# Layer 0 of a four-layer graph stack: transpositions by 32x32 blocks on VectorE and through memory instead of on TensorE

## The edit

In groups 3 to 14 of layer 0 the transpositions `tra` and `trb` leave TensorE. VectorE transposes each 32x32 block of the tile's 1024 features in one instruction into the buffer `raw` (`turn`); one transfer stores that in device memory, and four transfers load it back with the blocks in their places (`back`). ScalarE and VectorE then split the columns straight from SBUF. Groups 0 to 2 and 15 keep the TensorE transpositions. The features are now dealt to blocks with a stride of eight, so W2's rows, gamma and beta are loaded in that order.

```diff
+        def blocks_in(t):
+            return wide[:, t, :].rearrange("p (q a k) -> p q k a", q=4, k=HB)
+        def blocks_out(t):
+            return raw[:, 2 * (t % 2):2 * (t % 2) + 2, :].rearrange("p s f -> p (s f)").rearrange(
+                "p (q k a) -> p q k a", q=4, k=HB)
+        def column_blocks(t, h):
+            return wide[:, t, :].rearrange("p (j k b) -> p k j b", j=4, k=HB)[:, h * KB:(h + 1) * KB]
...
+            def spill_blocks(g, t):
+                sp.wait_ge(s0["turn"], nb(g, t))
+                sp.dma_start(spill[t], raw[:, 2 * (t % 2):2 * (t % 2) + 2, :].rearrange("p s f -> p (s f)")
+                             ).then_inc(spilled[t % 2], 16)
+            def take_blocks(g, t):
+                sp.wait_ge(spilled[t % 2], g * 32 + 16 * (t // 2 + 1) - 96)
+                of = spill[t].rearrange("(j a) (q n) -> q a j n", j=4, q=4)
+                for q in range(4):
+                    sp.dma_start(wide[q * Q:(q + 1) * Q, t, :].rearrange("a (j n) -> a j n", j=4), of[q]
+                                 ).then_inc(turned[t], 16)
...
+                if name == "turn" and by_blocks(g):
+                    dve.wait_ge(s0["norm2"], i)
+                    if t < 2:
+                        dve.wait_ge(s0["tra_hi"], i - 2)
+                    else:
+                        dve.wait_ge(spilled[t % 2], g * 32 - 80)
+                    dve.wait_ge(s["vi_sums"], KB)
+                    V.transpose(blocks_out(t), blocks_in(t)).then_inc(s0["turn"], 1)
...
                 if name in ("tra", "trb"):
-                    act.wait_ge(s0[name], i)
                     if name == "trb":
                         act.wait_ge(s0["lina"], i)
-                    copy(col_hi[:, t, :], ps[:, t, 0, :]).then_inc(s0[name + "_hi"], 1)
+                    if by_blocks(g):
+                        wait_blocks(act, g, t)
+                        copy(as_blocks(col_hi[:, t, :]), column_blocks(t, int(name == "trb"))).then_inc(s0[name + "_hi"], 1)
```

The first mixing takes the normalised rows and the mixing matrix unsplit, in one fp32 product per 128 columns (the form that layer 1 has). So the split of the normalised rows goes, and so does the addition of the two halves of the result on VectorE; the mixing matrix is split later (`msplit`), for the second mixing alone:

```diff
                 if name == "adj0":
+                    pe.wait_ge(s0["m_full"], i)
                     pe.wait_ge(s0["d_sum"], i)
-                    if not first(g):
-                        pe.wait_ge(s["final"], i - SLOTS)
-                    pe.wait_ge(s["split_lo"], nl(0, g, t))
-                    mix_transposed(t).then_inc(s0["adj0"], 1)
+                    pe.wait_ge(s["norm"], nl(0, g, t))
+                    mix_whole(t, normed[:, t, :], adj_in[:, t, :]).then_inc(s0["adj0"], 1)
...
-                        dve.wait_ge(s0["adj0_half"], i)
-                        V.tensor_tensor(blocks(wide[:, t, 0:F]), halves(t)[1], blocks(wide[:, t, 0:F]), ALU.add
-                                        ).then_inc(s0["adj0_full"], 1)
```

```diff
+            with nc.allow_non_contiguous_dma(reason="columns of eight rows each"):
+                for a, v in ((0, gamma_c), (8, beta_c)):
+                    act.dma_start(cols[:, a:a + 8], v.rearrange("(l k) h -> h l k", k=8)).then_inc(s["cols_loaded"], 16)
```

More of the change, by code:

```diff
@@ L52, in order_hyper @@
-        ("adj0_n", 2),
+        ("lin1", 0), ("adj0", 3), ("mid", 0), ("load_n", 0), ("split_n", 0), ("msplit", 0), ("lin1", 1),
+        ("msplit", 1), ("mid", 1), ("msplit", 2), ("msplit", 3), ("adj0hi", 3), ("midnorm", 0), ("midnorm", 1),
+        ("lin1", 2), ("mid", 2), ("tra", 0), ("resid", 0), ("seedb", 0), ("lin1", 3), ("load_n", 1), ("hprep_n", 0),
+        ("tra", 1), ("hprep_n", 1), ("mid", 3), ("seedb", 1), ("split_n", 1), ("resid", 2), ("hprep_n", 2),
+        ("stats_n", 0), ("trb", 0), ("seedb", 2), ("hprep_n", 3), ("resid", 3), ("lina", 0), ("binc_n", 0),
@@ new lines, in order_hyper @@
+        ("midnorm", 2), ("stats_n", 1), ("binc_n", 1), ("lina", 1), ("midnorm", 3), ("adj_n", 0), ("seedb", 3),
+        ("load_n", 2), ("load_n", 3), ("tra", 2), ("trb", 1), ("linb", 0), ("tra", 3), ("hyp_n", 0), ("store", 0),
+        ("trb", 2), ("lina", 2), ("binc_n", 2), ("norm_n", 0), ("hyp_n", 1), ("linb", 1), ("lina", 3), ("adjb", 0),
+        ("stats_n", 2), ("adjb", 1), ("binc_n", 3), ("trb", 3), ("norm_n", 1), ("split_n", 2), ("stats_n", 3),
+        ("hyp_n", 2), ("adj0_n", 0), ("adj0hi_n", 0), ("split_n", 3), ("linb", 2), ("hyp_n", 3), ("linb", 3),
@@ L53, in order_hyper @@
+        ("resid", 1), ("adj0hi_n", 1), ("norm_n", 2), ("store", 1), ("deg_n", 0), ("adjb", 2), ("norm_n", 3),
+        ("deg_n", 1), ("store", 2), ("adj0_n", 1), ("adj0_n", 2), ("adjb", 3), ("adj0hi_n", 2), ("store", 3),
     ]
@@ L63, in order_turn @@
[L63 to L67, removed]
@@ L68, in order_turn @@
-        ("adj0hi_n", 2), ("sumsplit0_n", 0), ("split_n", 3), ("p1_n", 0), ("adj0c_n", 1), ("adj0c_n", 2),
-        ("deg_n", 1), ("q1_n", 0), ("p2_n", 0),
+        ("msplit", 0), ("adj0hi", 3), ("resid", 0), ("adj0", 3), ("msplit", 1), ("seedb", 0), ("lin1", 0),
+        ("adj0hi_n", 0), ("adj_n", 0), ("msplit", 2), ("msplit", 3), ("mid", 0), ("lin1", 1), ("load_n", 0),
+        ("midnorm", 0), ("load_n", 1), ("load_n", 2), ("mid", 1), ("back_n", 0), ("stats_n", 0), ("hprep_n", 0),
+        ("adj0hi_n", 1), ("midnorm", 1), ("store", 0), ("lin1", 2), ("tra", 0), ("hprep_n", 1), ("mid", 2),
@@ new lines, in order_turn @@
+        ("lin1", 3), ("load_n", 3), ("hprep_n", 2), ("tra", 1), ("lina", 0), ("seedb", 1), ("norm_n", 0),
+        ("midnorm", 2), ("trb", 0), ("resid", 1), ("resid", 2), ("hprep_n", 3), ("split_n", 0), ("binc_n", 0),
+        ("trb", 1), ("store", 1), ("seedb", 2), ("mid", 3), ("stats_n", 1), ("lina", 1), ("resid", 3), ("stats_n", 2),
+        ("linb", 0), ("store", 2), ("tra", 2), ("binc_n", 1), ("midnorm", 3), ("hyp_n", 0), ("binc_n", 2),
+        ("linb", 1), ("adjb", 0), ("hyp_n", 1), ("norm_n", 1), ("adj0_n", 0), ("adj0c_n", 0), ("trb", 2), ("tra", 3),
@@ new lines, in order_turn @@
+        ("lina", 2), ("adj0_n", 1), ("binc_n", 3), ("split_n", 1), ("turn_n", 0), ("seedb", 3), ("store", 3),
+        ("sums0_n", 0), ("adjb", 1), ("p1_n", 0), ("norm_n", 2), ("back_n", 1), ("lina", 3), ("deg_n", 0),
+        ("stats_n", 3), ("trb", 3), ("hyp_n", 2), ("sumsplit0_n", 0), ("adj0c_n", 1), ("split_n", 2), ("q1_n", 0),
[3 rows of a table added]
+        ("p4_n", 0), ("mid_n", 0), ("mid_n", 1), ("adj0c_n", 3), ("linb", 3), ("adjb", 2), ("deg_n", 1),
+        ("midnorm_n", 0), ("split_n", 3), ("midnorm_n", 1), ("adjb", 3),
@@ new lines, in order_seven @@
+        ("seedb", 1), ("p1", 1), ("p2", 1), ("p6", 1), ("msplit", 2), ("load_n", 1), ("s5", 1), ("p5", 1),
+        ("msplit", 3), ("c11", 1), ("split_n", 0), ("adj0hi", 3), ("resid", 1), ("tra", 1), ("c22", 1), ("c12", 1),
+        ("stats_n", 0), ("p7", 1), ("mid", 2), ("relu0", 2), ("hprep_n", 0), ("trb", 0), ("p3", 1), ("hprep_n", 1),
+        ("lina", 0), ("p4", 1), ("midnorm", 2), ("relu0", 3), ("c21", 1), ("hprep_n", 2), ("seedb", 2), ("turn", 2),
+        ("hprep_n", 3), ("binc_n", 0), ("trb", 1), ("stats_n", 1), ("split_n", 1), ("norm_n", 0), ("binc_n", 1),
@@ new lines, in order_seven @@
+        ("lina", 1), ("mid", 3), ("linb", 0), ("norm_n", 1), ("adj0hi_n", 0), ("hyp_n", 0), ("linb", 1), ("back", 2),
+        ("store", 0), ("hyp_n", 1), ("adj0_n", 0), ("tra", 2), ("midnorm", 3), ("adjb", 0), ("adj0c_n", 0),
+        ("deg_n", 0), ("turn", 3), ("adj0_n", 1), ("seedb", 3), ("adjb", 1), ("back", 3), ("sums0_n", 0),
+        ("sumsplit0_n", 0), ("binc_n", 2), ("lina", 2), ("q1_n", 0), ("p1_n", 0), ("binc_n", 3), ("p2_n", 0),
+        ("resid", 2), ("adj0c_n", 1), ("c11_n", 0), ("p6_n", 0), ("p5_n", 0), ("s5_n", 0), ("trb", 2), ("load_n", 2),
@@ new lines, in order_seven @@
+        ("load_n", 3), ("c22_n", 0), ("tra", 3), ("resid", 3), ("p7_n", 0), ("c12_n", 0), ("store", 1),
+        ("relu0_n", 0), ("adj0hi_n", 1), ("p3_n", 0), ("c21_n", 0), ("p4_n", 0), ("stats_n", 2), ("mid_n", 0),
+        ("split_n", 2), ("lina", 3), ("stats_n", 3), ("hyp_n", 2), ("trb", 3), ("mid_n", 1), ("relu0_n", 1),
+        ("turn_n", 0), ("midnorm_n", 0), ("linb", 2), ("hyp_n", 3), ("norm_n", 2), ("midnorm_n", 1), ("turn_n", 1),
+        ("back_n", 0), ("split_n", 3), ("adj0hi_n", 2), ("norm_n", 3), ("linb", 3), ("adj0_n", 2), ("adjb", 2),
@@ L90, in order_seven @@
+        ("adj0c_n", 2), ("deg_n", 1), ("adj0_n", 3), ("adjb", 3), ("sumsplit0_n", 1), ("store", 2), ("back_n", 1),
+        ("store", 3), ("adj0c_n", 3), ("sums0_n", 1),
     ]
@@ L138, in last_hyper @@
     return [
[4 rows of a table removed]
[L143 to L151, removed]
+        ("resid", 0), ("load_n", 0), ("load_n", 1), ("q1", 1), ("tra", 0), ("p1", 1), ("p2", 1), ("tra", 1),
+        ("p6", 1), ("c11", 1), ("msplit", 0), ("p5", 1), ("s5", 1), ("msplit", 1), ("load_n", 2), ("p7", 1),
+        ("p3", 1), ("seedb", 0), ("resid", 1), ("c22", 1), ("c12", 1), ("p4", 1), ("seedb", 1), ("resid", 2),
+        ("c21", 1), ("adj_n", 0), ("load_n", 3), ("mid", 2), ("adj0hi", 3), ("stats_n", 0), ("msplit", 2),
+        ("relu0", 2), ("relu0", 3), ("store", 0), ("mid", 3), ("msplit", 3), ("seedb", 2), ("trb", 0), ("midnorm", 2),
```

(152 more changed lines are left out.)

85 lines of the change are left out of this document (30 added, 55 removed), and 12 rows, old and new, of the table LEAK.

## The computation

```python
def hypergraph_conv(x, adj, W, b):
    N, C, _ = adj.shape
    H = (adj != 0).astype(x.dtype)
    w = adj.reshape(N, -1)[:, :C]
    xw = jnp.einsum('ncd,hd->nch', x, W)
    Dn = jnp.einsum('nce,ne->nc', H, w)
    Dn = jnp.where(Dn > 0, 1.0 / Dn, 0.0)
    Be = H.sum(axis=1)
    Be = jnp.where(Be > 0, 1.0 / Be, 0.0)
    m = Be[:, :, None] * jnp.einsum('nce,nch->neh', H, xw)
    out = Dn[:, :, None] * jnp.einsum('nce,neh->nch', H, m)
    return out + b
...
h = jax.nn.relu(hypergraph_conv(x, adj, W1, b1))     # 512 -> 1024
h = layer_norm(h, gamma, beta)
y = hypergraph_conv(h, adj, W2, b2)                  # 1024 -> 512
return y + x
```

## Where the time went without the edit

| | |
|---|---|
| device time, median of 3 runs | 2572.03 us (2570.35 to 2572.43) |
| the profiled execution's own time | 2572.44 us |
| its span in the profile | 2570.6 us |
| TensorE busy | 2532.8 us (99%) |
| VectorE busy | 1593.0 us (62%) |
| ScalarE busy | 1453.9 us (57%) |
| GpSimd busy | 1555.0 us (60%) |
| granted TensorE clock | 0.999 |
| moved by DMA | 196.91 MB, mean 77 GB/s |

### Profiler output for the unedited kernel

One profiled execution on the slowest core, in us unless ns is written; L12 is line 12 of the kernel. 1 busy time (PEld: TensorE's weight loads), 2 busy tenths in 40 slices (PEclk: granted clock), 3 DMA queues, 4 the chain that ended last, 5 costly groups with the idle time before them and its releaser, 6 DMA issues.

```text
span 2570.6 us, 46797 instructions
## 1 busy us (share of the span) xinstructions
PE 2532.8 (99%) x13346; PEld 2151.5 (84%) x13346; DVE 1593.0 (62%) x3886; ACT 1453.9 (57%) x2714; POOL 1555.0 (60%) x2471
## 2 busy tenths in 40 slices
PE   7999999999999999999999999999999999999999
PEld 6778888888888888888888888888888887888887
DVE  7777777777777543333333335667676777677776
ACT  5455555555555554444444446666666666676665
POOL 7577666677666652222222225777777678887777
PEclk9999999999999999999999999999999999999999
DMA  4111111111111321111111112222212223434443
GB/s 136 54 58 45 40 47 39 43 44 40 43 39 45 105 80 58 45 59 43 61 43 61 43 65 80 84 79 97 97 65 98 93 86 108 151 129 147 150 144 121
DMA packets 146771, 196.91 MB, mean 77 GB/s; under 512 B 55571, under 2 KB 56595, under 8 KB 146710
## 3 DMA queue, kind: packets, MB, share of 16 engines
q1 hardware_dynamic: 138560, 183.55, 21.5%
q10 hardware_dynamic: 8150, 12.61, 1.6%
HBM read 129.00 MB, written 67.11 MB: 76 GB/s over the span
## 4 chain that ended last, share of the span: by engine, by line
PE 70%; issue 10%; POOL 9%; DVE 6%; ACT 3%; DMA 1%; ACTq 0%; POOLq 0%; DVEq 0%
PE ps L733 20%; PE ps L735 19%; PE ps L734 19%; PE ps L760 7%; PE ps L793 3%; POOL w_lo L1846 2%; POOL x_res L1991 2%; PE ps L750 1%; POOL normed L1977 1%; POOL rstd L1879 1%; DVE stats L1535 1%; ACT wide L1072 1%; ACT w_hi L1075 1%; POOL row_lo L1846 1%; PE ps L753 1%
## 5 line engine op out<-in xcount | busy, mean ns | idle before, releaser
L733 PE MATMUL ps<-w_hi,col_hi 128*128 128x512 f32 (+1 forms) x2024 | 801.7, 396 | 5.0 <-DVE w_lo L1409 1.5
L735 PE MATMUL ps<-w_hi,col_lo 128*128 128x512 f32 (+1 forms) x2024 | 778.2, 384 | 0.0
L734 PE MATMUL ps<-w_lo,col_hi 128*128 128x512 f32 (+1 forms) x2024 | 776.9, 384 | 0.0
L1409 DVE TENSOR_TENSOR col_lo<-ps,col_hi 128x512 fp32r<-128x512 f32 x448 | 298.4, 667 | 414.6 <-ACT col_hi L1075 412.6
L735 PEld LDWEIGHTS ps<-w_hi,col_lo 128*128 128x128 f32 x2024 | 380.9, 188 | 76.7
L733 PEld LDWEIGHTS ps<-w_hi,col_hi 128*128 128x128 f32 x2024 | 382.1, 189 | 74.4 <-issue 3.1
L734 PEld LDWEIGHTS ps<-w_lo,col_hi 128*128 128x128 f32 x2024 | 382.4, 189 | 67.4
L1075 ACT ACTIVATE col_hi<-ps 128x512 fp32r<-128x512 f32 x456 | 263.0, 579 | 230.6 <-PE ps L760 165.1
L733 PE MATMUL ps<-w_hi 128*128 128x512 f32 (+1 forms) x992 | 374.1, 377 | 11.1 <-DVE wide L1430 5.4
L1875 POOL TENSOR_TENSOR var_eps<-moments,eps_ln 128x1 f32<-128x1 f32 x256 | 50.6, 198 | 548.1 <-DVE moments L1426 541.2
L735 PE MATMUL ps<-w_hi,w_lo 128*128 128x512 f32 (+1 forms) x992 | 360.8, 364 | 0.0
(11 more groups left out here) (207 smaller groups left out, 4976.7 us busy)
## 6 DMA issues: line engine op xcount, KB each, us to landing
out<-x_res SPq DMA_DIRECT2D x256, 256.0 KB, 2.0
x_in<-out SPq DMA_DIRECT2D x192, 256.0 KB, 2.8
x_res<-out SPq DMA_DIRECT2D x128, 256.0 KB, 4.6
x_in<-x SPq DMA_DIRECT2D x64, 256.0 KB, 2.6
adj_in<-adj_t SPq DMA_DIRECT2D x96, 64.0 KB, 2.3
raw<-wk ACTq DMA_DIRECT2D x14, 256.0 KB, 4.6
raw<-w ACTq DMA_DIRECT2D x12, 256.0 KB, 2.6
raw<-w0a ACTq DMA_DIRECT2D x8, 256.0 KB, 5.0
```

The source lines that it names most:

```text
L733: nc.tensor.matmul(out_ap, lhs_hi, rhs_hi, start=start, stop=False, **checks)
L734: nc.tensor.matmul(out_ap, lhs_hi, rhs_lo, start=False, stop=False, **checks)
L735: return nc.tensor.matmul(out_ap, lhs_lo, rhs_hi, start=False, stop=stop, **checks)
L1409: return V.tensor_tensor(out_ap, full, f32(hi), ALU.subtract)
```

## Timing with the edit

Change in run time: +2.4%.

| | before | after |
|---|---|---|
| device time, median | 2571.89 us (4 runs) | 2633.99 us (4 runs, 2633.01 to 2635.27) |
| ratio, 95% interval | | 1.0243 (1.0225 to 1.0261), slower |
| span of the profiled execution | 2570.6 us | 2630.9 us |
| TensorE busy | 2532.8 us | 2516.8 us |
| VectorE busy | 1593.0 us | 1708.8 us |

The change cost 62 us. All of it lies in layer 0: from its end on the traces run alike, 60 us apart (layer 1's first mixing of hidden rows starts at 891.6 us before and at 951.8 us after).

What follows compares the result with a forecast made beforehand. Layer 0 was taken as bound by TensorE: 34 us from dropped transpositions plus 26 us from the unsplit first mixing make 60, less 12 for stalls and start, 48 us saved, giving 2524 us, range 2498 to 2562.

Steps and rivals of the forecast that it cites:

- the one for VectorE: Layer 0: VectorE's work per group rises from 35.7 us to some 37.5 to 41, almost as full as TensorE's 41.
- 12 us of stalls and start: Allowance taken back from the 60 us of savings for stalls and a slower start, leaving 48 us.
- Layer 0 was bound by TensorE before: In 46 us of layer 0's middle, TensorE is busy 45.6 us, VectorE 35.7, so work leaving TensorE shortens the span.
- Dropping TensorE's transpositions saves 34 us: In 12 of layer 0's 16 groups, 48 tiles each lose two times 0.35 us of transpositions on TensorE, 34 us.
- The unsplit first mixing saves 0.40 us a tile, 26 us: Layer 0's first mixing on TensorE falls from 0.87 to 0.47 us a tile, over 64 tiles 26 us.
- A blockwise transposition takes 1.1 to 1.9 us: The 128x1024 transposition added to VectorE per tile, estimated from passes over 512 columns at 0.69 and 0.95 us.
- The other operations of VectorE keep their price: VectorE's group estimate, 37.5 to 41 us, counted column splits reading SBUF and named no slowing by GpSimd.
- The trip through memory is hidden by the new orders: Each tile's store and four loads, several microseconds, are hidden by moving the next group's work forward.
- The way to a slower kernel: Transposition over 2 us and late trip make 12 groups VectorE-bound, 48 us or more each, about 2600 us; slower 0.08.
- A few microseconds lost at the start: Single-element loads of gamma and beta may cost a few microseconds at the kernel's start.

## Afterwards

### Why the prediction was wrong

It forecast 2524 us (2498 to 2562), 48 us faster; the kernel took 2634 us, 62 us slower. The main cause: in the changed groups VectorE became the engine that paces the work, with a transposition of 2.17 us a tile and with subtractions that GpSimd held up. It was busy 345 of 400 us there (before 303), and TensorE, idle 3 of 400 us before, stood idle 46. With the transposition cut to a quarter the kernel took 2589 us, with the transpositions back on TensorE 2577 us, and with the store and the loads left out the same 2636 us.

The step that failed is the one for VectorE: almost as full as TensorE, but never the limit, with 12 us of stalls and start to cover it. The waits cost about 93 us in its place. Two prices were behind that. The blockwise transposition took 2.17 us instead of 1.1 to 1.9, and older subtractions, priced as before, were held up by GpSimd. Neither explains it alone: with the transposition at 1.25 us, inside the forecast price, the kernel still took 2589 us, and with GpSimd's additions shortened and the transposition at its 2.2 us it took 2594 us, both above the range. The steps one by one:

- **Layer 0 was bound by TensorE before: right.** It was busy 397 of 400 us. But the prediction took the 46 us of the window that it read for the length of a group of four tiles, which is 53 us (a once-a-group instruction starts from 8.1 to 806.5 us, fifteen steps). VectorE's 35.7 us were so set against the wrong length; its true work was about 40 us a group. TensorE's work was read too short by the same factor, so this didn't change which of the two looked fuller.
- **Dropping TensorE's transpositions saves 34 us: right in mechanism, never paid out.** With both loads on VectorE cut (a quarter of the transposition, and GpSimd's residual additions on 16 of 512 columns) the kernel took 2552 us, 24 us under the version with the transpositions on TensorE. So most of the gain exists where VectorE has room.
- **The unsplit first mixing saves 0.40 us a tile, 26 us: wrong.** The prediction divided 2.84 us by 24 and took 24 records for six tiles; a product in plain fp32 leaves two records, so they were three tiles. Four such products take 0.81 us, against 0.87 us for the split form. The saving is about 0.06 us x 64 = 4 us.
- **A blockwise transposition takes 1.1 to 1.9 us: too small.** It took 2.17 us, because it reads with a stride of eight elements; without the stride 1.25 us, and that alone brought the kernel to 2589 us. The term is 48 x 2.17 = 104 us of VectorE instead of some 70.
- **The other operations of VectorE keep their price: missed, the other half of the cause.** Column splits from SBUF were seen, but not what GpSimd does to them. Subtractions whose two inputs are both in SBUF wait for GpSimd's long operations on SBUF. The change moved the columns' source from PSUM to SBUF (0.68 to 0.92 us, eight a group) and the mixing matrix's (0.28 to 0.92 us, four a group). With GpSimd's two residual additions shortened the matrix's low part fell to a median of 0.29 us and the kernel took 2594 us, while TensorE's wait for GpSimd itself stayed at 15.3 of 400 us.
- **The trip through memory is hidden by the new orders: right.** Without the store and the loads the kernel took 2635.6 us, the same.
- **The way to a slower kernel, groups bound by VectorE at about 2600 us: half right.** Its condition of a transposition over 2 us came true, that of a late trip didn't. Its number came near by luck: it set the group at 48 us or more, and a group took 52.8 us even before the change and about 58 after.
- **A few microseconds lost at the start: right.** VectorE's first operation on the constants' columns started at 13.0 instead of 6.3 us. That the loads of single elements are the reason is likely, not shown.

The sum in place of the prediction's: 34 us less for TensorE, 4 us less for the unsplit mixing, 7 us more at the start, and so about 93 us of waits for VectorE and GpSimd, to come out 62 us slower. Of these 82 us went when the two loads were cut. Where the last 11 us or so lie, in the orders or elsewhere, stays open. A part of the 93 us is not the wait itself but TensorE running at its lower clock after one, an estimated 13 us (last section).

### What to carry to other kernels

Work moved off a full engine pays only if the engine that takes it is still the emptier one afterwards. Set both against the true length of a period, read from an instruction that runs once in it. Count the new operation at its real access pattern, since a stride in SBUF can nearly double it, and count the old ones again if their inputs move from PSUM to SBUF, where GpSimd's operations stand in their way. And before dividing a busy time by a number of records, check how many records one call of the program leaves.

### What the runs showed of the hardware that wasn't expected

- One blockwise transposition of 128x1024 fp32 took 1.25 us with contiguous reads and 2.17 us with reads eight elements apart (medians of 48).
- A VectorE subtraction of 128x128 with both inputs in SBUF took between 0.28 and 1.37 us beside GpSimd's operations of 1.3 us. Shortening two of these brought the median from 0.77 to 0.29 us.
- Where the same subtractions stood beside GpSimd's operations but the transpositions were on TensorE, the 128x128 one took a median of 0.72 us, while TensorE stayed busy 397 of 400 us: there the slower price didn't show in the time.
- TensorE lost clock on top of the gaps. Two windows of the kernel after:

```profile
400.00:405.00 5.00, 2.80 (x13) 1.97 (x12) 4.46 (x14) 3.44 (x6) 0.00 (x0) 0.99 0.26 105
405.00:410.00 5.00, 5.00 (x19) 4.09 (x20) 2.99 (x11) 1.53 (x4) 2.11 (x8) 0.67 0.35 105
```

TensorE was busy 3.65 and 3.44 of 5 us from 380 to 390, without a gap from 390 to 400, and 2.80 of 5 from 400 to 405. Then the granted clock is 0.67 from 405 to 410, part of it at the lower of the two levels, 1.2 instead of 2.4 GHz. There the timeline has products of 512 columns 0.43 us apart instead of 0.23. The mean clock of the whole span was 0.993 after and 0.998 with either the short or the contiguous transposition. An estimate from these means: at half speed a clock 0.005 lower is 0.01 x 2631 = 26 us spent at the low level, half of it lost, 13 us. So a part of the 45 us of each of these runs is the clock coming back.
